# Edge tiles of sixteen (destination block, source block) classes, with source rows by one-hot products

## What was changed

The edges are sorted into 16 classes (destination block x source block). The number of tiles goes from 72 to 84, with the self loops from 76 to 88. The source rows of a tile come from one-hot products with xl, split into two fp32r parts (XS), and no longer from indirect gathers; the tables of source one-hots (ohs) are made like those of the destinations. The linear part of the logit, which travelled with the gathered row, is looked up by 84 small products. The source one-hots of the adjacency and of the convolution have 128 columns. Words hold six tiles of four bits. The matrix of counts is stored to memory and loaded again for the fourth graph layer.

```diff
-EB = ET + T
+CLASSES = T * T
+EB = (EDGES + CLASSES * (P - 1)) // P // QUAD * QUAD + QUAD
-LAG = QUAD + 1
-WORD = 8
+LAG = QUAD + 2
+WORD = 6
 # EdgeSort.vector
+        ch.link(v.tensor_tensor(m[:], cls[:].unsqueeze(1).to_broadcast([P, CLASSES, ET]),
+                                k.ramp_f[:, 0:CLASSES].unsqueeze(2).to_broadcast([P, CLASSES, ET]), ALU.is_equal))
-        for b in range(T):
+        for b in range(CLASSES):
             last = v.tensor_tensor_scan(rank[:, b, :], k.ones[:, 0:ET], m[:, b, :], 0.0, ALU.mult, ALU.add)
...
 # in the first feed-forward layer, at its second expert
+                if self.beside is not None:
+                    self.beside.owners(v)
 # Gat.sync
         for q in range(4):
-            sp.dma_start(self.dst_all[:, o], bcast(k.dst_d[o])).then_inc(self.dst_back[q].sem, 16)
+            for j, (to, frm, n) in enumerate(((self.oht, k.dst_d, EA // 4), (self.ohs, k.src_d, EB // 4))):
+                o = slice(q * n * P, (q + 1) * n * P)
+                sp.dma_start(to[:, o], bcast(frm[o])).then_inc(self.ends_back[j][q].sem, 16)
...
-                sp.dma_start(k.xl_d[t * P:(t + 1) * P, :], self.XL[:, t, :]).then_inc(self.rows_stored.sem, 16)
 # Gat.pool
-                gp.indirect_dma_start(self.G[:, u, :], None, k.xl_d,
-                                      bass.IndirectOffsetOnAxis(ap=k.src_i[:, i:i + 1].bitcast(U32), axis=0)
-                                      ).then_inc(k.pool_slot[u].sem, 16)
 # Gat.rows, before the last tile of xr
+    def linear_terms(self, pe, l):
+        k, h = self.k, EB // 2
+        pe.wait_ge(self.linear_parts.sem, self.linear_parts.at(l + 1))
+        if l == 0:
+            pe.wait_ge(self.owners.sem, self.owners.at(8))
+        for i in range(EB):
+            m = pe.matmul(k.ps[:, T + i // h, i % h * 12:(i % h + 1) * 12], self.ohs[:, i * P:(i + 1) * P],
+                          self.lp[:].rearrange("p t q -> p (t q)"), start=True, stop=True)
 # Gat.edge_products
-        words = self.words(pe)
+        words = self.words(pe, 0, 4)
         pe.wait_ge(self.rows_ready.sem, self.rows_ready.at(T * (l + 1)))
+        pe.wait_ge(self.linear.sem, self.linear.at(l + 1))
...
+                if i % WORD == 0 and len(words) < EW:
+                    words += self.words(pe, len(words), len(words) + 1)
-                for q in range(2):
-                    m = pe.matmul(bank, self.wide[:, i % DEEP, :],
-                                  self.XP[:, q].rearrange("p t n -> p (t n)")[:, bass.ds(at, D)],
-                                  start=False, stop=(q == 1 and self.by_vector(i)))
-                if not self.by_vector(i):
-                    self.landed(pe, l, i)
-                    m = pe.matmul(bank, k.ident[:], self.source(i), start=False, stop=True)
+                for j, parts in enumerate((self.XP, self.XS)):
+                    for q in range(2):
+                        m = pe.matmul(bank, self.wide[:, j if i >= T else 0, i % DEEP, :],
+                                      parts[:, q].rearrange("p t n -> p (t n)")[:, bass.ds(rows[j], D)],
+                                      start=False, stop=(j == q == 1))
 # Gat.scalar
+                m = a.activation(self.wide[:, 0, i % DEEP, :], self.oht[:, i * P:(i + 1) * P], ACT.Copy)
+                if i >= T:
+                    m = a.activation(self.wide[:, 1, i % DEEP, :], self.ohs[:, (i - T) * P:(i - T + 1) * P], ACT.Copy)
 # Gat.source_rows
+            v.tensor_tensor(self.XS[:, 1, t, :], self.XL[:, t, 0:D], self.XS[:, 0, t, :], ALU.subtract
+                            ).then_inc(self.rows_ready.sem, 1)
+        split3(v, ch, [self.lp[:, :, q] for q in range(3)], self.XL[:, :, D], self.lrest[:]
+               ).then_inc(self.linear_parts.sem, 1)
         for t in range(T):
+            if t == T - 1:
+                self.linear_rows(v, l)
...
             if t < T - 1:
-                words += self.words(v, len(words), min(EW, len(words) + 2))
+                words += self.words(v, len(words), min(EW, len(words) + 4))
 # Gat.edge_logits
-            if self.by_vector(i):
-                v.tensor_tensor(self.r[i % QUAD], k.ps[:, (i + T) % DEEP, :], self.source(i), ALU.add
-                                ).then_inc(self.summed.sem, 1)
 # Gat.choose and Gat.adjacency
-        v.tensor_scalar(self.os[l][i % DEEP], self.k.ramp[:], self.k.src_f[:, i:i + 1], None, ALU.is_equal)
+        v.tensor_scalar(self.os[l][i % DEEP], self.k.ramp[:, 0:P], self.k.src_f[:, i:i + 1], None, ALU.is_equal)
-                m = pe.matmul(k.ps[:, T:2 * T, :].rearrange("p b n -> p (b n)")[:, bass.ds(at, N)], half[u],
+                m = pe.matmul(k.ps[:, T:2 * T, :].rearrange("p b n -> p (b n)")[:, bass.ds(at, P)], half[u],
 # graph_conv: the same in its loop
-                    v.tensor_scalar(os_[u][:], k.ramp[:], k.src_f[:, edge], None, ALU.is_equal
+                    v.tensor_scalar(os_[u][:], k.ramp[:, 0:P], k.src_f[:, edge], None, ALU.is_equal
 # counts, stored in the second attention and loaded at the start of sage
+                        sp.dma_start(rows_of(k.counts_d), k.C[:].bitcast(F32)).then_inc(k.counts_stored.sem, 16)
+                        sp.wait_ge(k.counts_stored.sem, k.counts_stored.at(16))
+            sp.dma_start(k.C[:].bitcast(F32), rows_of(k.counts_d)).then_inc(counted.sem, 16)
```

More of the change, by code:

```diff
@@ L198, in vector @@
         v.tensor_scalar(self.starts[:], k.ramp_f[:, 0:ET], float(P), None, ALU.mult)
-        ch.link(v.tensor_copy(dst[:], k.drawn_dst[:]))
-        for b in range(T + 1):
-            last = v.tensor_scalar(ge[:, b, :], dst[:], float(P * b), None, ALU.is_ge)
+        drawn = (k.drawn_dst, k.drawn_src)
+        for j in range(2):
+            last = v.tensor_scalar(block[:, j, :], drawn[j][:], float(P), None, ALU.is_ge)
         ch.link(last)
-        ch.link(v.tensor_tensor(m[:], ge[:, 0:T, :], ge[:, 1:T + 1, :], ALU.subtract))
+        for b in range(2, T):
+            for j in range(2):
+                last = v.scalar_tensor_tensor(block[:, j, :], drawn[j][:], float(P * b), block[:, j, :],
+                                              ALU.is_ge, ALU.add)
+            ch.link(last)
@@ L204, in vector @@
+        for j in range(2):
+            v.scalar_tensor_tensor(local[:, j, :], block[:, j, :], -float(P), drawn[j][:], ALU.mult, ALU.add)
+        ch.link(v.scalar_tensor_tensor(cls[:], block[:, 0, :], float(T), block[:, 1, :], ALU.mult, ALU.add))
+        ch.link(v.tensor_tensor(m[:], cls[:].unsqueeze(1).to_broadcast([P, CLASSES, ET]),
+                                k.ramp_f[:, 0:CLASSES].unsqueeze(2).to_broadcast([P, CLASSES, ET]), ALU.is_equal))
         v.tensor_reduce(self.tot[:], m[:], AX.X, ALU.add).then_inc(k.counted.sem, 1)
-        for b in range(T):
+        for b in range(CLASSES):
@@ L215, in vector @@
-        ch.link(v.tensor_tensor_scan(end[:], k.ones[:, 0:T], tiles[:], 0.0, ALU.mult, ALU.add))
+        ch.link(v.tensor_tensor(rank[:], rank[:], m[:], ALU.subtract))
+        v.tensor_copy(self.pay[:, :, 0], local[:, 1, :])
+        v.tensor_scalar(self.pay[:, :, 1], local[:, 0, :], 1.0, None, ALU.add)
+        v.tensor_copy(self.pay[:, :, 2:4], k.drawn_ea[:])
+        v.tensor_copy(self.pay[:, :, 4], k.drawn_ew[:])
+        v.wait_ge(k.ranked.sem, k.ranked.at(1))
+        v.tensor_copy(off[:], k.ps[:, 7, 0:CLASSES])
@@ new lines, in vector @@
+        ch.link(v.tensor_copy(n_c[:], k.ps[:, 7, CLASSES:2 * CLASSES]))
+        half = CLASSES // 2
+        for h in range(2):
+            o = slice(h * half, (h + 1) * half)
+            ch.link(v.tensor_tensor(below, self.starts[:].unsqueeze(1).to_broadcast([P, half, ET]),
+                                    n_c[:, o].unsqueeze(2).to_broadcast([P, half, ET]), ALU.is_lt))
+            ch.link(v.tensor_reduce(tiles[:, o], below, AX.X, ALU.add))
+        ch.link(v.tensor_tensor_scan(end[:], k.ones[:, 0:CLASSES], tiles[:], 0.0, ALU.mult, ALU.add))
@@ L223, in vector @@
[L223 to L240, removed]
@@ new lines, in vector, with owners @@
+        ch.close()
+    def owners(self, v):
+        k, end, owner = self.k, self.end, self.owner
+        ch = Chain(v, k.dve_step)
+        room = self.m[:].rearrange("p c j -> p (c j)")
+        over = self.rank[:].rearrange("p c j -> p (c j)")
+        digit, digits = [room[:, n * EW * WORD:(n + 1) * EW * WORD].rearrange("p (w u) -> p w u", u=WORD)
+                         for n in range(2)]
+        tiles = k.ramp_f[:, 0:EB]
+        ch.link(v.memset(owner[:], 0.0))
+        third = CLASSES // T - 1
+        for n, (to, of) in enumerate(((owner[:, T:EA], end[:, 0:CLASSES - 1]),
+                                      (self.dst_owner[:], end[:].rearrange("p (a b) -> p a b", b=T)[:, 0:third, T - 1]))):
+            step, count = (T, CLASSES - 1) if n == 0 else (1, third)
+            for part in range(step):
+                o = slice(part * EB // step, (part + 1) * EB // step)
+                w = EB // step
```

(102 more changed lines are left out.)

261 lines of the change are left out of this document (121 added, 140 removed).

## The program it belongs to

```python
for k in range(3):
    xl = x @ Wl[k] + bl[k]
    xr = x @ Wr[k] + br[k]
    ef = ea2 @ We[k]                                   # ea2: 2 numbers an edge
    m = jax.nn.leaky_relu(xl[src2] + xr[dst2] + ef, 0.2)
    logit = m @ att[k]
    alpha = _segment_softmax(logit, dst2, n)
    out = segment_sum(xl[src2] * alpha[:, None], dst2, n) + b_out[k]
    x = relu(layernorm(out + x) * gamma[k] + beta[k])
```

## The kernel as it stood

| what | before |
|---|---|
| median of three runs | 1955.25 us |
| the profiled execution's own time, and its span | 1956.19 us, 1954.4 us |
| TensorE matmul busy | 1842.7 us (94%) |
| VectorE busy | 961.4 us (49%) |
| ScalarE busy | 507.4 us (26%) |
| GpSimd busy | 320.7 us (16%) |
| granted TensorE clock, mean | 0.982 |
| DMA | 357.48 MB, 183 GB/s |
| indirect gathers of source rows (L1767) | 216, from 571.9 to 1043.1 us |

### Profiler output for the unedited kernel

The page is one execution under the profiler, slowest core; times in us unless marked ns, Lnnn a source line. Parts: engine busy times, 40 slices in busy tenths (PEclk is TensorE's granted clock), DMA queues, the critical chain, the costliest instruction groups (busy, mean ns, idle before and its releaser), DMA issues. The chain is left out here.

```text
span 1954.4 us, 27066 instructions
## 1 busy us (share of the span) xinstructions
PE 1842.7 (94%) x8821; PEld 1036.8 (53%) x8843; DVE 961.4 (49%) x2874; ACT 507.4 (26%) x1390; POOL 320.7 (16%) x343
## 2 busy tenths in 40 slices
PE   7999999999899999999998889979789999999999
PEld 4464557677544434543453333336445444578776
DVE  9672643000169886997698821156543123330102
ACT  1172641111134362225223521246110000110000
POOL 0000001333327403730472000000000000010001
PEclk9999999999989999999999999989899999999999
DMA  4102019998277505740478179935360242049884
GB/s 172 55 22 76 1 53 395 399 350 322 36 245 242 144 1 169 221 114 1 140 207 289 57 290 421 421 134 184 130 237 33 92 181 105 11 182 388 325 325 149
DMA packets 156345, 357.48 MB, mean 183 GB/s; under 512 B 29072, under 2 KB 38560, under 8 KB 148268
## 3 DMA queue, kind: packets, MB, share of 16 engines
q1 hardware_dynamic: 133228, 285.42, 39.5%
q0 software_dynamic: 22976, 70.23, 12.1%
HBM read 333.91 MB, written 21.69 MB: 182 GB/s over the span
## 5 line engine op out<-in xcount | busy, mean ns | idle before, releaser
L1294 PEld LDWEIGHTS ps<-tokT,w 128*128 128x128 f32 x2304 | 259.8, 192 | 11.4 <-issue 6.7
L1294 PE MATMUL ps<-tokT,w 128*128 128x128 f32 x2304 | 260.6, 275 | 3.8 <-DVE tokT L1444 2.3
L1767 POOL DMA_INDIRECT w<-xl_d,src_i x216 | 214.7, 994 | 292.4 <-DMA xl_d<-XL 224.3
L1863 PE MATMUL ps<-XP,wide 128*128 (+1 forms) x456 | 185.2, 507 | 0.0
L1868 PE MATMUL ps<-w,ident 128*128 128x512 f32 x270 | 140.7, 602 | 7.2 <-DMA w<-xl_d,src_i 6.9
L1863 PEld LDWEIGHTS ps<-XP,wide 128*128 128x128 f32 x456 | 81.4, 188 | 72.6 <-issue 67.6
L1978 ACT ACTIVATE wide<-oht 128x128 fp32r<-128x128 bf16 x228 | 68.1, 308 | 197.8 <-PE ps L1868 177.9
L1313 PE MATMUL ps<-w,O 128*128 128x512 f32 x256 | 111.2, 592 | 0.0
L1529 POOL DMA_INDIRECT spread_d<-N,slot x12 | 11.8, 980 | 577.3 <-DVE slot L1401 574.2
L1463 DVE TENSOR_TENSOR hT<-act,ps 128x512 f32<-128x512 f32 x20 | 13.8, 688 | 177.3 <-ACT act L1349 177.3
L2140 DVE SCALAR_TENSOR_TENSOR w<-ps,w 128x512 f32<-128x512 f32 x144 | 98.4, 683 | 4.0 <-PE ps L1868 3.5
(11 more groups left out here) (543 smaller groups left out, 3050.2 us busy)
## 6 DMA issues: line engine op xcount, KB each, us to landing
w<-L_ffn_W SPq DMA_DIRECT2D x16, 2048.0 KB, 13.5
w<-L_ffn_W SPq DMA_DIRECT2D x8, 4096.0 KB, 19.4
w<-fc1P SPq DMA_DIRECT2D x32, 1024.0 KB, 16.5
w<-fc2P SPq DMA_DIRECT2D x30, 1024.0 KB, 18.5
w<-L_ffn_w_down SPq DMA_DIRECT2D x10, 2048.0 KB, 14.7
w<-L_ffn_w_gate SPq DMA_DIRECT2D x20, 1024.0 KB, 9.5
w<-L_ffn_w_up SPq DMA_DIRECT2D x20, 1024.0 KB, 12.2
w<-L_ffn_w SPq DMA_DIRECT2D x8, 2048.0 KB, 14.5
```

Of the source, the lines that this page charges most:

```text
L1294: m = pe.matmul(k.ps[:, 1 + (q * ins + i) % 4, s * P:(s + 1) * P], self.W1[u][i][:, f, (q * T + s) * P:(q * T + s + 1) * P], self.tokT[:, ...
L1767: gp.indirect_dma_start(self.G[:, u, :], None, k.xl_d, bass.IndirectOffsetOnAxis(ap=k.src_i[:, i:i + 1].bitcast(U32), axis=0)).then_inc(k. ...
L1863: m = pe.matmul(bank, self.wide[:, i % DEEP, :], self.XP[:, q].rearrange("p t n -> p (t n)")[:, bass.ds(at, D)], start=False, stop=(q == 1 ...
```

## Expected

TensorE was taken to pace the edge products. Layer 0 plus 20, products 3 x 5 less 7, later starts 8, adjacency minus 9, convolution minus 4, the rest plus 6: plus 29, 1984 us, range 1945 to 2010.

## Timing with the edit

Run time went up by 2.7%.

The changed kernel took 2008.95 us, the median of four runs (2005.22 to 2013.03), against 1955.53 us: a ratio of 1.0274 with a 95% interval of 1.0249 to 1.0299, 53 us slower. The forecast was 1984 us with 1945 to 2010 as its range. The profiled execution has a span of 2009.2 us, 54.8 us longer than before.

What follows compares the result with a forecast made beforehand.

Steps and rivals of the forecast that it cites:

- Edge products: Attention layers' edge-product loops, paced by TensorE: five passes, 1.03 us a tile; 91 us for 90, plus 4 for words.
- words read in the loop: Edge-product loop: eleven words read by TensorE, about 0.4 us each, add 4 us a layer.
- the waits for gathered rows: Edge products: gathers leave, almost nothing waited for them in layers 1 and 2; less 7 us with the slow first layer.
- without a gap: Layer 1 before the change: TensorE's edge products run unbroken from 768.67 to 858.38 us.
- Later starts: Before the first edge product: more index broadcast and VectorE work, plus 20 us in layer 0, 4 in each other layer.
- Adjacency: Adjacency loops: 128-column one-hots give 0.38 us a tile for 0.46, 33 us against 36, minus 9 in all.
- Convolution: Convolution's loop, 46 us for 72 tiles before: the change takes 4 us off.
- The sort, the owners and the counts: Heavier sort, owners inside the feed-forward, and counts stored and reloaded: plus 6 us together.
- The time named for the other side: Whole kernel: layer 0's VectorE index work and word reads hide, 20, 8 and 12 us fall away, about 1944; faster 0.17.

## Afterwards

### Why the change made the kernel slower, and where the forecast was off

The main cause is the number of tiles. Sixteen classes, each padded to whole tiles, make 88 tiles of 76, and every tile is paid in three loops of edge products (1.05 us each), three loops that build the adjacency (0.45 us) and the convolution (0.58 us). With the loops cut to the former 76 tiles and all else of the change in place, the kernel took 1937.7 us, against 2008.95 with all of them and 1955.5 before the change. So twelve tiles cost 71 us. Without them the change would have won 17 us, though that run leaves out the edges sorted into them, so the gain cannot be had this way.

The forecast had the direction right, but its size was about half: plus 29 us, where the kernel took 53 more, 1 us inside the upper end of the range. That it came so near owes something to misses that cancelled: it put too much on the starts, and too little on the adjacency, the convolution and three stages that it gave no term. Step by step:

1. *Edge products: "88 tiles of 76, so a layer comes to 91 us in place of 90", plus 4 for words read in the loop, less 7 in all for the waits for gathered rows.* The mechanism held. Five passes of 512 columns a tile gave 1.049 us against 1.03 forecast, and a layer 92.3 us against 89.5. The words cost nothing visible here: with so much queued, TensorE went on through the reads. In sum it was plus 5.5 us in the three layers where 8 were forecast. The forecast's "without a gap" was not quite so: before, TensorE waited for gathered rows 3.3 / 1.9 / 1.7 us in the three layers, about the 7 us of the forecast, and in the changed kernel there is no such wait. Layer 0 took 94.2 us with 88 tiles against 94.3 with 76; its first products still ran at a lower clock (0.72 from 591 to 597 us), behind TensorE's idle time.

2. *Later starts, from the first projection to the first edge product: plus 20 in layer 0 (11 for broadcasting twice the indices, 9 for VectorE's work behind them) and 4 in each of the others.* Right in kind, too large in sum: plus 16.9, 3.4 and 0.4 us. Without the four transfers of source indices, and with VectorE's work kept, this stage of layer 0 fell from 47.9 to 42.3 us. So the transfers are 5.6 us, where 11 had been given to all the additional index bytes; making four more table pieces and the rest of the wait ahead of the biases is 3.5, and VectorE's chain of source parts, linear terms and word reads behind them 7.7. The forecast took the biases to begin at 559.79 us; the first of the two began at 559.19.

3. *Adjacency (one-hots of destination and source multiplied to a 512 x 512 matrix): "With 128 columns I expect 0.38 us, for 88 tiles 33 us against 36".* This step failed, and it is most of what the sum lacked: the three took 11.2 us more, where 9 less was forecast. The forecast priced the narrower operands and put nothing for TensorE's queue, which for each tile forms a place from a word (a packed integer with the classes of six tiles) and every six tiles stops 0.70 us around the read of the next. With constant places, and so no reads and no arithmetic in the loop, the adjacencies took 32.9 / 32.9 / 32.6 us, the forecast value, at granted clocks of 0.57 to 0.61; with the queue's work in place 39.3 to 41.4. How much of it is reads and how much arithmetic between them was not separated. With 1,024 columns a tile on TensorE the same queue work hardly shows: with 512-column one-hots put back a tile took 0.47 us, against 0.46 before the change. Narrowing thus saved 4.9 to 7.5 us in the three adjacencies (41.4 to 42.9 us each when wide), and about 5 us of it were lost in the products behind them.

4. *TensorE's clock was not in the forecast.* With a quarter of the columns to stream, TensorE was granted 0.55 in the adjacencies, mostly the lower of its levels. That looks like the cause of the long adjacency and is not: the run with constant places was faster at 0.61, and with zero products that held the clock at 1.00 the adjacencies took 41.0 to 41.5 us and the whole kernel the same 2008.5. The price lies in the first products behind. The aggregations (the adjacency times xl) took 23.4 / 22.8 / 26.8 us and went back to 21.2 / 21.2 / 25.7, the times before the change, with the clock held; behind the convolution it is between 0.9 and 2.7 us. The Trainium skill ("TensorE: Matmul & The Clock Gate", "What's actually happening") says that the throttled state is the default and activity releases it; by that, thinning TensorE's work can slow the work that comes next, and the trace agrees in the eight products of 4.70 us that take 3.70 at the full clock.

5. *Convolution: minus 4.* The term was mis-sized. The loop took 48.6 us for 84 tiles against 47.5 for 72, and there were 3.5 us more behind it. A tile did become cheaper, 0.58 us against 0.66, and with 512-column one-hots the loop took 53.8; but 42 us for 84 tiles would have needed 0.50 us each. The clock is not what kept it from that, as the loop took 48.1 us with the clock held at 1.00. ScalarE is: it was busy 46.64 of 47 us there, against 40.32 of 46 before, and its work for a tile, two operations, did not get smaller. No run that gave ScalarE less to do was made, so this rests on the trace.

6. *The sort, the owners and the counts: plus 6.* Nothing of the sort shows: the first projection of the attention layers starts at 543.4 us where it started at 544.0. The stages from the second feed-forward to the convolution and from the gate (which chooses the experts behind the third graph layer) to the end are 1.7 and 2.0 us longer.

7. *Minima and softmax, between the edge products and the adjacency, had no term.* They took 16.3 / 14.1 / 14.1 us against 13.1 / 12.2 / 14.2, 5 us more. With 76 tiles they took 13.0 / 13.0 / 14.4, so most of it goes with the tiles.

The time named for the other side (1944 us, if VectorE's index work and the word reads hide) did not come: TensorE's reads hid in the edge products and the index work did not hide.

### What to carry to other kernels

Where data are sorted into padded classes, finer classes make cheaper tiles and more of them; count the tiles first, and multiply by every loop that runs over them. Before narrowing an operand, ask what else a step holds: once its columns no longer cover them, the queue's register arithmetic and word reads (the adjacencies here) or another engine's work (ScalarE in the convolution) become the pace. And a stage that gets thin on TensorE can leave a slower clock to the next one, so the stage behind is to be read too.

### What the runs showed of the hardware

- A loop with two 128 x 128 x 128 float16 products a tile took 40.3 us for 88 tiles at a granted clock of 0.54, and 41.2 us with a 512-column product of zeros added to each tile, at a granted clock of 1.00. With the word reads and register arithmetic of TensorE's queue gone, and no filler, it took 32.9 us at 0.61.
- The same word reads that came with a stop of 0.70 us each in the thin loop left no gap in the loop of five 512-column passes a tile (no wait of TensorE from 797 to 890 us).
- GpSimd's clearing of 10,752 bf16 elements a partition took 9.08 us, and a VectorE operation of 0.55 us that started 0.12 us after it took 9.24 us. The Trainium skill ("SBUF — State Buffer", "Who interferes with whom") calls the port pair that the two engines share an exclusive lock, on which the one that comes second fully blocks when VectorE's operation uses both pairs; the trace agrees to the length of the clearing.
- Counted as one pass for bf16 and fp32r and as four for float32, products of 512 columns came out at 0.206 us a pass in the kernel before (68 passes in 14.01 us) and at 0.210 in the changed one, which has no float32 product in that loop (five passes in 1.049 us).
